# Products on zeros in the first pauses, a transfer of its own for the token weights, and pooling in 64 by 64 tiles

### What is the reference?

```python
# per batch: x is 256 x 192; windows of 4 tokens at stride 2 give 127 rows
A = tanh(x @ W_w.T + W_b + b)
scores = A @ V_w.T + V_b
w = softmax(scores[idx])                 # idx: 127 windows of 4 tokens
h = einsum("pl,plt->pt", w, x[idx]) @ P_w.T + P_b
h = h + attention(layernorm(h))          # 12 heads, latent rank 64
h = h + ffn(layernorm(h))                # 8 experts, top 2, one shared expert
```

### What does the change do?

Thirteen products on zeros stand ahead of the first token products, where eight stood, and nine more stand between the first stages. The token weights (192 KB) come by themselves, and the score weights by a second transfer; the loads are reordered and batches 2 and 3 come one by one. Pooling is done in tiles of 64 rows (partitions) by 64 weight columns against a band of 64 columns: the upper and the lower 64 rows write into two banks, ScalarE copies both, and VectorE adds the one column that both halves give. The constant tile `max_rows` is cleared by VectorE instead of GpSimd. The bank table and the order of calls on every engine are new.

```diff
-LOADED_WITH = (0, 1, 2, 2, 4, 4, 6, 6)
+LOADED_WITH = (0, 1, 2, 3, 4, 4, 6, 6)
...
             load_params()
             load_shifts()
+            load_score()
             load_frames(0, 1)
+            load_tokens(1, 1)
             load_pooled()
-            load_tokens(1, 1)
             load_frames(1, 1)
+            load_tokens(2, 1)
+            load_frames(2, 1)
             load_attn()
             load_heads()
-            load_tokens(2, 2)
-            load_frames(2, 2)
+            load_tokens(3, 1)
+            load_frames(3, 1)
             load_tokens(4, 2)
             load_frames(4, 2)
             load_tokens(6, 2)
...
-                pool.tensor_tensor(diag[:], strided(wide_eye[:, 1:2], [[1, 2], [0, 2]], [[1, P]]),
-                                   win_e[:, n, :, :].unsqueeze(3).to_broadcast([128, 2, 2, P]),
+                pool.tensor_tensor(diag[:], strided(wide_eye[:, EYE + 1:EYE + 2], [[1, 2], [0, 2]], [[1, HW]]),
+                                   win_e[:, n, :, :].unsqueeze(3).to_broadcast([128, 2, 2, HW]),
...
-                act.activation(pooledT[:, n % 2, :], pool_ps(n), ACT.Copy).then_inc(s["pooledT_copied"], 1)
+                out_ = pooledT[:, n % 2, :].rearrange("p (t n) -> p t n", t=2)
+                low, high = (pool_ps(part, n).rearrange("p (t n) -> p t n", t=2) for part in range(2))
+                act.activation(out_[:, :, 0:HW], low, ACT.Copy).then_inc(s["pooledA_copied"], 1)
+                act.activation(out_[:, :, HW:P], high[:, :, 1:HW], ACT.Copy).then_inc(s["pooledB_copied"], 1)
...
+            def join_pooled(n):
+
+                dve.wait_ge(s["pooledB_copied"], n + 1)
+                shared = pooledT[:, n % 2, :].rearrange("p (t n) -> p t n", t=2)[:, :, HW - 1:HW]
+                dve.tensor_tensor(shared, shared, pool_ps(1, n).rearrange("p (t n) -> p t n", t=2)[:, :, 0:1],
+                                  ALU.add).then_inc(s["pooledT_joined"], 1)
...
-                for m in range(8):
-                    pe.matmul(banks[m][:, 0:GW], zeros[:, 0:128], zeros, start=True, stop=True)
+            def idle_product(n, *free):
+
+                bank_free(free)
+                pe.matmul(bank("idle", n)[:, 0:GW], zeros[:, 0:128], zeros, start=True, stop=True)
...
                 for tile, at in enumerate((0, CUT)):
                     for parity in range(2):
-                        last = mm(pool_ps(n)[:, tile * P:(tile + 1) * P], frames[:, n, parity, at:at + 128],
-                                  band[:, n % 2, parity, :], start=(parity == 0), stop=(parity == 1))
-                last.then_inc(s["pooledT_psum"], 1)
+                        for half_ in range(2):
+                            for part in range(2):
+                                rows = slice(part * HW, (part + 1) * HW)
+                                last[part] = pe.matmul(
+                                    pool_ps(part, n)[half_ * 64:(half_ + 1) * 64, tile * HW:(tile + 1) * HW],
+                                    frames[rows, n, parity, at + half_ * 64:at + (half_ + 1) * 64],
+                                    band[rows, n % 2, parity, :], start=(parity == 0), stop=(parity == 1),
+                                    tile_position=(part * HW, half_ * 64))
+                last[0].then_inc(s["pooledA_psum"], 1)
+                last[1].then_inc(s["pooledB_psum"], 1)
```

More of the change, by code:

```diff
@@ L33 @@
 EYE = 130
+HW = 64
 DZ = D + 1
@@ L48 @@
 THIRDS = (6, 3, 0)
-LOADED_WITH = (0, 1, 2, 2, 4, 4, 6, 6)
+LOADED_WITH = (0, 1, 2, 3, 4, 4, 6, 6)
 BANK = {
[L53 to L66, removed]
[4 rows of a table removed]
-    "amax": (7,),
+    "tok": (0, 1, 2, 4, 1, 0, 5, 3),
+    "pooled": (0, 3, 3, 0, 2, 3, 1, 6, 1, 2, 1, 7, 2, 0, 6, 4),
+    "h": (1, 0, 7, 4, 3, 3, 7, 2),
+    "z1T": (2, 6, 7, 2, 7, 7, 6, 3),
+    "lat": (4, 7, 6, 1, 7, 7, 3, 3),
+    "maxT": (2, 6, 4, 4, 7, 5, 6, 5),
+    "val": (2, 7, 1, 6, 6, 1, 6, 7),
+    "q": (7, 6, 1, 4, 2, 4, 1, 5, 2, 3, 0, 2, 5, 3, 6, 5),
+    "max": (1, 6, 4, 2, 4, 7, 6, 5, 7, 1, 6, 3, 2, 4, 1, 0, 2, 0, 7, 3, 0, 6, 1, 5, 2, 1, 5, 7, 5, 0, 2, 5),
+    "s": (6, 5, 3, 4, 6, 1, 7, 3, 5, 4, 5, 6, 2, 0, 3, 7, 6, 0, 3, 5, 0, 6, 5, 3, 5, 6, 7, 3, 1, 0, 6, 3),
+    "ctx": (7, 5, 2, 0, 2, 0, 1, 5),
+    "att": (7, 5, 2, 0, 3, 0, 5, 0),
+    "z2T": (3, 6, 0, 5, 2, 1, 3, 7),
+    "gate": (3, 6, 2, 6, 1, 1, 3, 7),
[4 rows of a table added]
+    "amax": (5,),
+    "idle": (0, 1, 2, 3, 4, 5, 6, 7, 0, 0, 0, 0, 0, 1, 1, 1, 1, 1, 2, 2, 2, 2),
 }
@@ L217, in win_ps, with pool_ps @@
             return bank("tok", n)[:, 2 * D:2 * D + 6]
-        def pool_ps(n):
-            return bank("pooled", n)[:, 0:2 * P]
+        def pool_ps(part, n):
+            return bank("pooled", 2 * n + part)[:, 0:2 * HW]
         def h_ps(n):
@@ L757, in _ @@
             window_exp(1)
+            copy_pooledT(0)
+            copy_pooledT(1)
             tanh(3)
+            copy_h(0)
+            window_exp(2)
+            copy_h(1)
             tanh(4)
-            window_exp(2)
-            copy_pooledT(0)
+            tanh(5)
+            copy_pooledT(2)
+            tanh(6)
+            tanh(7)
             window_exp(3)
-            tanh(5)
-            copy_h(0)
+            copy_z1T(0)
+            copy_z1T(1)
             window_exp(4)
[L766 to L770, removed]
             copy_h(2)
             copy_pooledT(3)
-            copy_z1T(0)
-            copy_z1T(1)
             copy_lat(0)
-            copy_h(3)
             copy_lat(1)
             copy_pooledT(4)
+            copy_q(0, 0)
+            copy_q(1, 0)
+            copy_q(0, 1)
+            copy_q(1, 1)
             copy_z1T(2)
@@ L809, in _ @@
             exps(1, 1, 0)
[L810 to L813, removed]
+            copy_maxT(1)
+            copy_pooledT(6)
+            copy_h(4)
+            copy_ctxT(0)
+            copy_pooledT(7)
+            copy_z1T(3)
+            copy_h(5)
             exps(0, 0, 1)
             exps(0, 1, 1)
-            copy_maxT(2)
             exps(1, 0, 1)
             exps(1, 1, 1)
+            copy_lat(3)
+            high_w13(0, 0)
+            high_w13(0, 1)
+            copy_q(0, 3)
+            copy_q(1, 3)
+            copy_z1T(4)
+            high_w13(0, 2)
+            high_w13(1, 0)
+            copy_lat(4)
+            high_w13(1, 1)
+            high_w13(1, 2)
+            high_w13(2, 0)
+            copy_z1T(5)
+            copy_maxT(2)
+            copy_q(0, 4)
+            copy_ctxT(1)
+            high_w13(2, 1)
+            copy_lat(5)
+            high_w13(2, 2)
+            copy_q(1, 4)
+            copy_maxT(3)
             high_w2(0)
-            copy_ctxT(0)
             high_w2(1)
+            copy_h(6)
+            exps(0, 0, 2)
+            second_hi(0)
+            copy_q(0, 5)
+            copy_q(1, 5)
+            exps(0, 1, 2)
             high_w2(2)
[L823 to L826, removed]
             exps(1, 0, 2)
             exps(1, 1, 2)
[L829 to L845, removed]
             exps(0, 0, 3)
             exps(0, 1, 3)
-            second_hi(1)
             exps(1, 0, 3)
             exps(1, 1, 3)
-            copy_lat(7)
+            copy_ctxT(2)
+            copy_z2T(0)
+            copy_maxT(4)
+            copy_ctxT(3)
+            copy_z1T(6)
+            copy_h(7)
+            copy_lat(6)
+            copy_maxT(5)
+            second_hi(1)
+            copy_q(0, 6)
+            copy_q(1, 6)
             second_hi(2)
@@ L870, in _ @@
             exps(1, 1, 5)
+            copy_z2T(1)
+            second_hi(3)
+            copy_z2T(2)
+            copy_z1T(7)
+            copy_ctxT(4)
+            copy_lat(7)
             copy_z2T(3)
-            copy_ctxT(5)
             copy_maxT(6)
-            gate_tanh(0)
+            copy_q(0, 7)
+            copy_q(1, 7)
             silus(0)
-            copy_maxT(7)
+            second_hi(4)
             inner_his(0)
-            silus(1)
             exps(0, 0, 6)
@@ L881, in _ @@
             exps(1, 0, 6)
+            copy_z2T(4)
             exps(1, 1, 6)
+            weigh_pair(0)
+            copy_ctxT(5)
+            copy_ctxT(6)
+            copy_maxT(7)
+            gate_tanh(0)
+            silus(1)
             exps(0, 0, 7)
@@ L1243, in _ @@
+            window_recip(1)
+            norm_mean(0, 0)
+            score_sums(3)
+            norm_stats(0, 1)
+            norm_mean(0, 1)
+            norm_apply_1(0)
+            score_sums(4)
+            join_pooled(2)
+            measure_gate()
+            norm_apply_1(1)
+            score_sums(5)
+            score_sums(6)
+            window_max(3)
+            measure_w2(0)
             window_max(4)
-            measure_w2(0)
+            score_sums(7)
             measure_w2(1)
+            window_recip(2)
@@ L1261, in _ @@
             measure_w13(5)
+            join_pooled(4)
+            norm_apply_1(2)
+            value_copy(1)
+            maxima(0, 0, 0)
+            maxima(0, 1, 0)
+            maxima(1, 0, 0)
```

(227 more changed lines are left out.)

569 lines of the change are left out of this document (179 added, 390 removed), and 8 rows, old and new, of the table BANK.

### Where does the old version spend its time?

How to read it: one execution, slowest core, us unless ns; L and a number is a source line. 1 busy time by engine, 2 the same in 40 slices (tenths; PEclk the granted TensorE clock), 3 DMA queues, 4 the chain that set the end, 5 groups by cost and what they waited for, 6 DMA issues and landing times.

```text
span 162.1 us, 3785 instructions; the slowest of 8 cores (157.2 to 162.1 us)
## 1 busy us (share of the span) xinstructions
PE 148.8 (92%) x1307; PEld 107.9 (67%) x1307; DVE 102.0 (63%) x301; ACT 95.4 (59%) x242; POOL 87.1 (54%) x147
## 2 busy tenths in 40 slices
PE   7487799999999999999999999999999999999930
PEld 2267799999989866787676546646754465855620
DVE  0003612689868996898547898864689774645550
ACT  3012033544483799973777889796847467667630
POOL 7335038786475132324413151989855669879660
PEclk9999999999999999999999999999999999999995
DMA  4999999300000000000000000000000003000003
GB/s 100 177 243 234 230 277 379 134 0 2 2 6 0 1 5 1 4 0 1 5 1 4 5 5 0 0 0 4 0 0 4 2 0 82 20 0 2 0 4 96
DMA packets 3960, 8.22 MB, mean 51 GB/s; under 512 B 643, under 2 KB 2171, under 8 KB 3941
## 3 DMA queue, kind: packets, MB, share of 16 engines
q1 hardware_dynamic: 3829, 7.77, 18.1%
q10 hardware_dynamic: 112, 0.20, 0.5%
HBM read 7.17 MB, written 0.78 MB: 49 GB/s over the span
## 4 chain that ended last, share of the span: by engine, by line
PE 77%; DMA 8%; ACT 4%; DVE 3%; SPq 2%; issue 2%; POOL 1%; POOLq 1%; DVEq 0%; ACTq 0%
PE psum L1444 68%; DMA xT<-in_x_t 8%; PE psum L1602 3%; PE psum L1612 2%; PE psum L1624 1%; PE psum L1517 1%; ACT silu L736 1%; ACT L669 1%; DVE res L1173 1%; POOL inner_lo L492 1%; DVE inner L1154 1%; POOLq L87 1%; DVE row_max L1118 1%; PE psum L1574 1%; ACT L736 1%
## 5 line engine op out<-in xcount | busy, mean ns | idle before, releaser
L1444 PE MATMUL psum<-z2T,w_hi 64*128 64x508 f16 (+1 forms) x144 | 32.4, 379 | 0.1
L492 POOL TENSOR_TENSOR inner_lo<-inner,inner_hi 128x254 f16<-128x254 f32 x36 | 23.2, 670 | 7.6 <-ACT inner_hi L749 7.5
L1154 DVE SCALAR_TENSOR_TENSOR inner<-psum,inner_scale,silu 128x254 f32<-128x254 f32 x36 | 15.6, 474 | 14.5 <-ACT silu L736 13.1
L1444 PE MATMUL psum<-tok_params,xT 96*128 96x192 f32 (+1 forms) x64 | 17.8, 440 | 4.1 <-DMA xT<-in_x_t 4.1
L479 POOL TENSOR_TENSOR res<-res,pair 127x384 f32<-127x384 f32 x17 | 17.0, 1001 | 6.5 <-ACT pair L726 6.2
L1444 PE MATMUL psum<-z2T,w_lo 64*128 64x508 f16 (+1 forms) x72 | 20.4, 376 | 0.0
L1444 PE MATMUL psum<-w_hi,inner_hi 128*127 128x192 f16 x72 | 18.3, 254 | 1.0 <-POOL inner_lo L492 1.0
L1444 PEld LDWEIGHTS psum<-tok_params,xT 96*128 96x128 f32 (+1 forms) x64 | 15.5, 267 | 5.5 <-DMA tok_params<-in_tok_pack 3.2
L1118 DVE TENSOR_REDUCE row_max<-psum 127x3 f32<-127x381 f32 x32 | 15.9, 542 | 3.3 <-PE psum L1444 3.1
L1444 PE MATMUL psum<-w_hi,inner_lo 128*127 128x192 f16 x72 | 17.7, 246 | 0.0
L1444 PE MATMUL psum<-w_lo,inner_hi 128*127 128x192 f16 x72 | 17.7, 246 | 0.0
(11 more groups left out here) (133 smaller groups left out, 319.5 us busy)
## 6 DMA issues: line engine op xcount, KB each, us to landing
w_raw<-in_w SPq DMA_DIRECT2D x3, 576.0 KB, 16.9
xT<-in_x_t SPq DMA_DIRECT2D x3, 392.0 KB
frames<-in_x SPq DMA_DIRECT2D x3, 386.0 KB, 12.8
w_raw<-in_w SPq DMA_DIRECT2D x1, 864.0 KB, 15.0
head_params<-in_heads SPq DMA_DIRECT2D x1, 416.0 KB, 11.7
frames<-in_x SPq DMA_DIRECT2D x2, 193.0 KB, 7.7
out<-res SPq DMA_DIRECT2D x1, 336.0 KB, 2.6
out<-res SPq DMA_DIRECT2D x2, 168.0 KB, 2.1
```

The lines of the kernel that those rows point to most:

```text
L492: pool.tensor_tensor(inner_lo[:, half_, part], inner[:, half_, part], inner_hi[:, half_, part], ALU.subtract).then_inc(s["inner_lo_done"], 1)
L1154: dve.scalar_tensor_tensor(inner[:, half_, part], h_bank(n, 1)[:, part], inner_scale[:], silu[:, half_, part], ALU.mult, ALU.mult).then_in ...
L1444: return pe.matmul(out_, lhsT, rhs, start=start, stop=stop)
```

### What were the times without the change?

| | value |
|---|---|
| median of 3 runs | 163.0 us |
| time of the profiled execution | 163.88 us |
| span of its slowest core (core 3) | 162.1 us |
| spans of the 8 cores | 157.2 to 162.1 us |
| TensorE busy on core 3 | 148.8 us (92%) |
| VectorE, ScalarE, GpSimd busy | 102.0, 95.4, 87.1 us |
| loads, KB: tok_params, wide_eye, p_tok | 288.5, 65, 193 |
| loads, KB: attn_params, head_params | 320, 416 |
| loads, KB: tokens and frames of one batch | 196 and 193 |

### What was predicted before the run?

The prediction took TensorE to bound the kernel and summed 5 + 2 - 0.9 - 1 as about 5.5 us less, from 163.0 to 157.5 us. Range: 153.8 to 161.3 us in 8 of 10 cases.

### Did it help?

The kernel now needs 2.0% more time.

The changed kernel takes 166.5 us (median of 4 runs, 165.1 to 167.3), the kernel before 163.1 us beside it: the ratio is 1.0198, with a 95% interval of 1.0142 to 1.0254. It is slower by 2.0%; 157.5 us was forecast. In some executions of these kernels the cores of one die, or of both, end later than the others at a lower clock, and these are called slow; the eight behind this ratio are all fast.

The account below looks back on a forecast made before the run.

Parts of the forecast that it names:

- TensorE bounds the kernel: Whole kernel: TensorE's work before the 18.24 us wait ends, or shortened behind it, comes off the end.
- Earlier transfers give 5 us less 0.9: Early stage: batch 2 arrives near 14 us, letting TensorE do about 5 us of work; batch 3, near 19, loses 0.9.
- Zero products give back 2 us: Token products behind the wait: keeping TensorE busy holds the fast clock, 5.4 us instead of 7.69, giving back 2 us.
- Pooling loses about 1 us: Pooling: 32 instructions at 35 to 45 ns take 1.1 to 1.4 us, against 1.05; about 1 us lost over eight batches.
- off the path: Beside TensorE: GpSimd's shorter bands and the small additions on ScalarE and VectorE were said not to lengthen the path.
- The strongest way to the other side: Pooling: 64 by 64 products neither overlap nor load in parallel, 17 us more less 6.5, 173 us; slower overall had 0.11.
- The sum: Whole kernel: 5 + 2 - 0.9 - 1, given as about 5.5 us less, from 163.0 to 157.5 us.

### Why was the prediction wrong?

**The main cause of the measured outcome is ScalarE's new order: two more switches between Silu and Exp, in a place where TensorE waits for the result. They keep TensorE standing for 2 us on every core, over half of the pauses that the changed kernel has and the kernel before has not.** Between 30 and 145 us TensorE stood for 4.0 to 4.2 us on each of the eight cores of the changed kernel and for 0.4 us in the kernel before. With the first two Silus computed in Exp's table it stood for 2.1 to 2.2 us. The mean span of all cores fell by the same 2.1 us (160.7 to 158.5 us), and the time of the slowest core by 3.3 us (166.5 to 163.2 us, the medians of four runs each, which overlap: 165.1 to 167.3 and 161.9 to 166.4). That is about the whole loss against the kernel before, which took 163.1 us with and without its first two Silus in Exp's table (ratio 0.9999, 0.9969 to 1.0028): there the loads stand where nothing waits for them. It is not the whole miss of 9.0 us against the forecast. The rest is the other pauses of the new order, and a clock that fell for longer on some cores than on others, so that the slowest ended 3.9 us behind the mean of all, where it was 1.5 us before. Nor is the old order of calls a remedy: with the transfers, the products on zeros and the new pooling in it the kernel took 171.0 us, with the clock at half for 20 to 24 us on four of its cores.

The trace shows the mechanism of the switches: Silu's load of 1.28 us, Silu, three short conversions, Exp's load of 1.28 us, and only then the exponentials whose bank the next products need, for which TensorE stood 1.74 us; a second time round it stood 0.50 us. Two of eight cores had their clock fall to 1.2 GHz right behind the first pause, for 3.4 us; with the two Silus changed none did. The page "ScalarE: Activation LUTs" of the Trainium skill, section "What ACT_TABLE_LOAD costs", has about 1283 ns for the load, and this trace agrees (1.28 us). It adds a drain of about 1380 ns to each switch; the trace shows none here, since Silu starts 1.30 us after its load began, and Exp's load starts 0.02 us after the conversion ahead of it ended.

Point by point:

- *TensorE bounds the kernel, so all that it finishes early comes off the end.* This step failed. It took the stretch behind 18 us as one gapless piece, which it was only in the old order of calls. The diff wrote a new order for every engine, and no term of the sum stood for that: 3.7 us of new pauses between 30 and 145 us on every core, 2 of them for the switches. On core 7, where the clock never fell before the end, TensorE was busy 37.55 us of the 40 from 50 to 90 us, against 39.88 on core 5 of the kernel before; 1.74 of the difference is the first pause for the exponentials.
- *Earlier transfers give 5 us less 0.9.* The arrival was right: the token products of batch 2 start at 11.2 to 13.3 us on the eight cores ("near 14" was forecast), and no core waited for batch 3. The pauses behind hid it. With the two Silus changed the mean of all cores was 158.5 us, 1.3 us below the kernel before; the dies' medians in the best of these executions were 156.4 and 156.5 us, 3.4 us below. How much of that is due to the transfers no run shows: alone in the old order they gave 162.0 and 162.9 us in two runs and far more in two others.
- *Zero products give back 2 us.* The first products did run at 2.4 GHz, 1.47 us where 2.90 stood. But the clock did not stay: on the slowest core it was at half for 13.6 us from 12 us on. In the old order these products alone changed nothing in the time (163.1 us, ratio 0.998, 0.994 to 1.003) though the mean of all cores went from 160.0 to 159.1 us. In the changed kernel the 14 added ones took 3.8 us off the median core (163.9 to 160.1 us), more than the 2 us of the forecast, and only 0.7 us off the time (167.2 to 166.5 us), which is within the noise. So the term was right in kind for most cores and worth next to nothing on the slowest, which sets the time. The page "TensorE: Matmul & The Clock Gate" of the Trainium skill, section "Part 1: The HAM clock gate (the "warmup" mystery)", has it that activity releases the throttle and that the moment varies from run to run. The traces agree with the first (behind the 13 products on zeros the first eight token products took 1.6 us or less on all eight cores), and show the moment vary between the cores of one execution: in the kernel before, the clock rose before 6 us on three cores and at 20 to 24 us on five.
- *Pooling loses about 1 us.* Wrong in sign for TensorE itself: 32 instructions in 0.69 us, 22 ns each, where 35 to 45 ns were forecast; from start to start 0.62 us against 0.89 before, 2.2 us over eight batches. But the two copies and the addition behind it are not off the path, as was said. With the pooling alone in the old order TensorE stood 1.7 us more between 30 and 145 us, 1.2 us of it for the addition, and the kernel took 165.4 us, against 163.4 us without it.
- *The strongest way to the other side was 64 by 64 products that don't overlap.* They do overlap, at 19 ns each from start to start; the danger lay elsewhere.
- *The sum.* Its terms, 5 + 2 - 0.9 - 1, make 5.1 us and not the 5.5 us that were taken off; that moves the forecast by 0.4 us and decides nothing.

What stays open: the rest of the pauses. With the switches out of the way TensorE still stood 1.7 us more between 30 and 145 us than in the kernel before, of which 0.7 us are for a Silu (near 134 us in the changed kernel) and 0.3 us for exponentials (near 71 us). Nor is it settled what makes the clock fall on one core of eight and not on its neighbour with the same program. Since the time is that of the slowest core, one such fall is enough: with the two Silus changed the runs still spread from 161.9 to 166.4 us.

### What carries over to other kernels?

When a diff rewrites the order of calls, walk through the function of each call on ScalarE and count the switches between tables before costing anything else: three became five here, in a place where the product behind needed the result at once. The loads behind which nothing waited cost nothing that ten runs could show. And price an early gain on the slowest core: 14 added products on zeros took 3.8 us off the median core and 0.7 us off the time, because one core of eight lost more to its clock.

### What did the runs show that was not expected?

TensorE stayed at half its clock while it was busy 99% of the time (9.89 us of 10, at a mean of 0.58), and how long differed from core to core of one execution: not at all on core 7, 13.6 us on core 3 of the changed kernel, 24 us on core 5 of the kernel with all three parts in the old order. Core 3's clock fell at 11.6 us, 2 us after TensorE had stood for 1.35 us to wait for a transfer. Core 7 stood for 1.02 us at the same place and for 1.05 us at 15.5 us, and its clock did not fall.

The granted clock reads as 1.00 until its first change is recorded. On core 3 of the kernel before the page shows full clock from the start, while eight token products took 2.90 us there and 1.54 us on core 2. The length of a known product tells the level; the strip does not, early in a span.

Thirty-two fp32 products of 64 by 64 on four tiles passed in 0.62 us, 19 ns each from start to start, where eight of 128 by 127 took 0.89 us: 1.4 times as fast, with four times the instructions.
